# A four-block transformer kernel: the identity loaded on ScalarE's queue, half of the first feed-forward layer moved into the attention's tail, and the last norm of that block moved behind the retention's first rotations

## The diff under test

It has three parts.

1. The load of the identity is issued first on ScalarE's DMA queue, and no longer as the seventh on SyncE's. GpSimd sets `v` to one before it waits for the identity, and not after its eight copies.
2. In the attention's last unit the output projection of the first tile is one group of scores earlier. The root of that tile's norm is made by GpSimd (a power of -0.5, in `inverse_root`), no longer by ScalarE's Sqrt and a reciprocal. The turn of the tile goes in between the last scores, its copy to VectorE, and the four matmuls of `spread_out` with their Relus are done at the end of the attention, between the last applications of V and the last unit's inverses. The next block begins with the output projection of the other half.
3. The norm of the second tile is taken apart: its statistics stand behind the first rotations, its root is GpSimd's, its last step stands behind the first `decay_q`, its turn behind the first `products`, its copy behind the first `read_flip`. ScalarE calls Sqrt and Silu once each on one column, ahead of their first real use.

```diff
-    TAIL_BANKS, PROJECT_AT = 2, ALONE + 2 * GH
+    TAIL_BANKS, PROJECT_AT, TURN_FIRST_AT = 2, ALONE + GH, ALONE + 7 * GH
...
-                if k == 0:
-                    sp.dma_start(identf[:], io["ident"]).then_inc(ident_loaded, 16)
...
+            nc.gpsimd.memset(v[:], 1.0).then_inc(ones_set, 1)
             pool.wait_ge(ident_loaded, 16)
...
+                if u == UNITS - 1:
+                    pool.wait_ge(half_set, 1)
+                    pool.wait_ge(stats_ready, 1)
+                    inverse_root(nc.gpsimd, mean_var, shifted[:], minus_half[:], inverse[:], shift_done, 1, inverse_ready)
...
+            act.dma_start(identf[:], io["ident"]).then_inc(ident_loaded, 16)
             act.dma_start(bias[:], io["bias0"]).then_inc(bias_loaded, 16)
...
-            act.wait_ge(eps_set, 1)
-            act.wait_ge(stats_ready, 1)
-            nc.scalar.activation(deviation[:], mean_var[:, :, 1], ACT.Sqrt, bias=eps[:, 0:1]).then_inc(deviation_ready, 1)
+            def relu(f):
+                act.wait_ge(hidden_done, f + 1)
+                nc.scalar.activation(hidden[:, f], hidden_ps[f], ACT.Relu, bias=held["b1"][:, f:f + 1])
+
+            relu(0)
             read_out(UNITS - 1)
-            act.wait_ge(x1_turned, 1)
-            nc.scalar.activation(x1t[:, 0], turn_ps, ACT.Copy)
+            for f in range(1, INTER // P):
+                relu(f)
...
-            dve.wait_ge(deviation_ready, 1)
-            norm_apply(nc.vector, y1, lambda c: x1[:, 0, c:c + 1], deviation[:], inverse[:], mean_var, norm_chain, Count(), normed)
+            dve.wait_ge(inverse_ready, 1)
+            norm_apply(nc.vector, y1, lambda c: x1[:, c:c + 1], inverse[:], mean_var, normed)
+            dve.wait_ge(x1_turned, 1)
+            nc.vector.tensor_copy(x1t, turn_ps).then_inc(x1t_ready, 1)
...
+            def spread_out(f):
+                if f == 0:
+                    pe.wait_ge(x1t_ready, 1)
+                if f == 2:
+                    pe.wait_ge(probs_ready, SCORES)
+                nc.tensor.matmul(hidden_ps[f], held["w1"][:, f * P:(f + 1) * P], x1t, start=True, stop=True).then_inc(hidden_done, 1)
...
-                                if 0 <= n - PROJECT_AT < CPT * GH:
+                                if n - PROJECT_AT < CPT * GH:
                                     project_first((n - PROJECT_AT) // GH)
+                                if n - TURN_FIRST_AT in range(GH):
+                                    turn_first()
+            spread_out(0)
             for part in range(2):
                 apply(UNITS - 1, CPB - 1, part)
+            spread_out(1)
             flip_last_sums()
-            turn_first()
+            spread_out(2)
             spread_last_inverses()
+            spread_out(3)
...
+def inverse_root(pool, mean_var, shifted, minus_half, inverse, shift_done, count, done):
+
+    pool.tensor_scalar(shifted, mean_var[:, :, 1], EPS, 1.0, ALU.add, ALU.mult).then_inc(shift_done, 1)
+    pool.wait_ge(shift_done, count)
+    pool.tensor_tensor(inverse, shifted, minus_half, ALU.pow).then_inc(done, 1)
...
+        act.wait_ge(eps_set, 1)
+        nc.scalar.activation(ready_tables[:, 0:1], eps[:], ACT.Sqrt)
+        root(0)
+        act.wait_ge(turned[0], 1)
+        nc.scalar.activation(x1t[:], turn1_ps, ACT.Copy).then_inc(x1t_ready, 1)
+        root(1)
+        nc.scalar.activation(ready_tables[:, 1:2], eps[:], ACT.Silu)
+        for f in range(FB):
+            act.wait_ge(h_done, f + 1)
+            nc.scalar.activation(h[:, f], h_ps[:, f], ACT.Relu, bias=b1[:, f:f + 1]).then_inc(h_ready, 1)
+        read_turn2(0)
+        return lambda: read_turn2(1)
...
-        spread_out(0)
         for c in range(CPT):
...
-        spread_out(1)
+        for f in range(FB):
+            nc.tensor.matmul(h_ps[:, f], w1[:, f * P:(f + 1) * P], x1t[:], start=True, stop=True).then_inc(h_done, 1)
         turn(1, 0, 1)
         gather_in(1)
         between()
-        pe.wait_ge(x2t_ready, 1)
-        turn(1, 1, 2)
+
+        def last_turn():
+            pe.wait_ge(x2t_ready, 1)
+            turn(1, 1, 2)
+
+        return last_turn
...
         start(0, 1, wo_done, xb_ready, 1)
-        norm_stats(nc.vector, y1, stats[0], mean_var[0], chain[0], Count(0), stats_ready[0], passed)
-        finish(0, 1, 1, 0)
-        for t in range(TILES):
-            start(1, t, y_done, x1b_ready, t + 1)
-            norm_stats(nc.vector, y2, stats[1], mean_var[1], chain[0], Count(t + 1), stats_ready[1], passed)
-            finish(1, t, t + 1, t + 1)
+        norm_stats(nc.vector, y1, stats[0], mean_var[0], chain, Count(0), stats_ready[0], passed)
+        finish(0, 1, 1)
+        start(1, 0, y_done, x1b_ready, 1)
+        norm_stats(nc.vector, y2, stats[1], mean_var[1], chain, Count(1), stats_ready[1], passed)
+        finish(1, 0, 1)
+        start(1, 1, y_done, x1b_ready, 2)
+        return lambda: norm_stats(nc.vector, y2, stats[1], mean_var[1], chain, Count(2), stats_ready[1], passed), lambda: finish(1, 1, 2)
...
+                if c == 0:
+                    last_root()
+                    keep_last_x2()
...
             read_flip(0, 1)
+            read_last_turn2()
...
             for z in range(2):
                 rope(0, 0, z)
+            last_stats()
             decay_q(0, 0)
+            last_apply()
...
                 products(c)
+                if c == 0:
+                    last_turn()
```

More of the change, by code:

```diff
@@ L121, in attend @@
         wo_ps, turn_ps = max_ps[:, 2], max_ps[:, 3]
-        xb, y1, x1, x1t = held["xb_first"], held["y1"], held["x1"], held["x1t"]
+        xb, y1, x1, x1t, hidden = (held[n] for n in ("xb_first", "y1_first", "x1_first", "x1t_first", "h_first"))
+        hidden_ps = [wo_ps, turn_ps, score_ps[:, 0], score_ps[:, 1]]
         stats, mean_var = sb("b_stats", [P, CPT, 6]), sb("b_mean_var", [P, CPT, 2])
-        deviation, inverse, eps = sb("b_deviation", [P, CPT]), sb("b_inverse", [P, CPT]), sb("b_eps", [P, 1])
+        shifted, inverse, minus_half = sb("b_shifted", [P, CPT]), sb("b_inverse", [P, CPT]), held["minus_half"]
         w_high, w_low = held["w_high"], held["w_low"]
@@ L158, in attend @@
         attended_ready = sem("b_attended_ready")
-        eps_set, xb_ready, wo_done, y_ready, passed = sem("b_eps_set"), sem("b_xb_ready"), sem("b_wo_done"), sem("b_y_ready"), sem("b_passed")
-        stats_chain, norm_chain, stats_ready = sem("b_stats_chain"), sem("b_norm_chain"), sem("b_stats_ready")
-        deviation_ready, normed, x1_turned = sem("b_deviation_ready"), sem("b_normed"), sem("b_x1_turned")
+        half_set, xb_ready, wo_done, y_ready, passed = sem("b_half_set"), sem("b_xb_ready"), sem("b_wo_done"), sem("b_y_ready"), sem("b_passed")
+        stats_chain, shift_done, stats_ready = sem("b_stats_chain"), sem("b_shift_done"), sem("b_stats_ready")
+        inverse_ready, normed, x1_turned = sem("b_inverse_ready"), sem("b_normed"), sem("b_x1_turned")
+        x1t_ready, hidden_done = sem("b_x1t_ready"), sem("b_hidden_done")
         block = ctx.enter_context(nc.Block())
@@ L299, in _ @@
                                       by_head).then_inc(place_ready, 1)
-            nc.gpsimd.memset(v[:], 1.0).then_inc(ones_set, 1)
-            nc.gpsimd.memset(eps[:], EPS).then_inc(eps_set, 1)
+            nc.gpsimd.memset(minus_half[:], -0.5).then_inc(half_set, 1)
             for i in range(len(SIDES)):
@@ L576, in turn_first @@
                 for c in range(CPT):
-                    done = nc.tensor.transpose(turn_ps[:, c * P:(c + 1) * P], x1[:, 0, c], identf[:])
+                    done = nc.tensor.transpose(turn_ps[:, c * P:(c + 1) * P], x1[:, c], identf[:])
                 done.then_inc(x1_turned, 1)
+            def spread_out(f):
[4 more added lines that the diff above has]
+                nc.tensor.matmul(hidden_ps[f], held["w1"][:, f * P:(f + 1) * P], x1t, start=True, stop=True).then_inc(hidden_done, 1)
             def flip_last_sums():
@@ L657, in norm_stats, with norm_apply @@
     last.then_inc(done, 1)
-def norm_apply(dve, y, out, deviation, inverse, mean_var, chain, chained, done):
-    dve.reciprocal(inverse, deviation).then_inc(chain, 1)
-    dve.wait_ge(chain, chained.next())
+def inverse_root(pool, mean_var, shifted, minus_half, inverse, shift_done, count, done):
+    pool.tensor_scalar(shifted, mean_var[:, :, 1], EPS, 1.0, ALU.add, ALU.mult).then_inc(shift_done, 1)
+    pool.wait_ge(shift_done, count)
+    pool.tensor_tensor(inverse, shifted, minus_half, ALU.pow).then_inc(done, 1)
+def norm_apply(dve, y, out, inverse, mean_var, done):
     for c in range(CPT):
@@ L666, in norm_apply, with project_out_and_ffn @@
     last.then_inc(done, 1)
-def project_out_and_ffn(nc, ctx, held, ps, turn2_ps):
+def project_out_and_ffn(nc, ctx, held, ps, turn2_ps, eps, eps_set, passed):
     FB = INTER // P
@@ L686, in project_out_and_ffn @@
     x2b, x2t, gb = held["x2b"], held["x2T"], held["gn_b"]
-    eps = sb("c_eps", [P, 1])
     attended, x = held["attended"], held["residual"]
```

(80 more changed lines are left out.)

## The computation

```python
# x: 4 batches x 1024 tokens x 128, float32
x = layernorm(x + attention(x))          # 16 heads of 8, rotary, softmax, out @ wo.T + bo
x = layernorm(x + ffn(x))                # relu(x @ W1 + b1) @ W2 + b2, 128 -> 512 -> 128
x = layernorm(x + retention(x))          # 8 heads of 128, rotary on 64 dims, silu(Q), silu(K), silu(V),
                                         # decaying causal mask, sum of heads, group norm
x = layernorm(x + coupled_rotation(x))   # three cycles of a small network
```

## Baseline

| | |
|---|---|
| median of 3 runs | 406.19 us (405.76 to 441.46) |
| profiled execution, its own time | 406.33 us |
| its span, slowest core (core 4) | 404.5 us (the cores: 395.9 to 404.5) |
| PE, DVE, ACT, POOL busy in the span | 360.0, 258.5, 248.7, 76.9 us |
| stretch 0 to 10.30 us | PE busy 7.04, granted TensorE clock 1.00 |
| stretch 10.30 to 21.10 us | PE busy 7.91, granted clock 0.68 |
| stretch 60 to 212 us (attention) | PE busy 147.29, ACT 127.32, DVE 120.41, clock 0.98 |
| stretch 226 to 259 us (end of attention to first rotations) | PE busy 26.91, clock 0.90 |
| stretch 259 to 275 us | PE busy 14.25, clock 0.89 |
| stretch 275 to 345 us (retention) | PE busy 70.00, clock 1.00 |

### One profiled run, no edit

How to read it: one execution, slowest core, us unless ns; L and a number is a source line. 1 busy time by engine, 2 the same in 40 slices (tenths; PEclk the granted TensorE clock), 3 DMA queues, 4 the chain that set the end, 5 groups by cost and what they waited for, 6 DMA issues and landing times. The chain is left out here.

```text
span 404.5 us, 6765 instructions; the slowest of 8 cores (395.9 to 404.5 us)
## 1 busy us (share of the span) xinstructions
PE 360.0 (89%) x2570; PEld 208.5 (52%) x2570; DVE 258.5 (64%) x459; ACT 248.7 (61%) x477; POOL 76.9 (19%) x100
## 2 busy tenths in 40 slices
PE   6787799699999999999999798599999999985970
PEld 2344333233333333333343486489999999973630
DVE  0888989489999999999301333544435653885346
ACT  1299178488888888888989324544453457542342
POOL 1621100001010306120101203432232242412000
PEclk9699979799999999999999699899999999995555
DMA  7100084100000000000000000000000000000000
GB/s 178 43 0 0 5 260 122 54 28 4 18 14 15 18 5 27 3 28 4 29 5 26 2 0 0 0 2 2 0 2 1 2 2 1 2 0 2 1 0 26
DMA packets 10552, 9.38 MB, mean 23 GB/s; under 512 B 4920, under 2 KB 7640, under 8 KB 10392
## 3 DMA queue, kind: packets, MB, share of 16 engines
q1 hardware_dynamic: 10376, 8.96, 7.7%
q10 hardware_dynamic: 144, 0.00, 0.0%
HBM read 8.45 MB, written 0.32 MB: 22 GB/s over the span
## 5 line engine op out<-in xcount | busy, mean ns | idle before, releaser
L439 DVE TENSOR_REDUCE b_half_max<-b_max_ps 128x2 f32<-128x1024 f32 x128 | 151.2, 1217 | 18.6 <-PE b_max_ps L506 18.4
L381 ACT ACTIVATE b_early<-b_score_ps 128x512 f32<-128x512 f32 x240 | 130.4, 601 | 30.7 <-PE b_score_ps L631 21.2
L631 PE MATMUL b_score_ps<-b_q,b_k 64*128 64x512 f32 x240 | 89.4, 459 | 3.6 <-DMA b_q<-b_shift_t 3.6
L506 PE MATMUL b_max_ps<-b_k,b_q 64*128 64x512 f32 x256 | 84.7, 469 | 4.3 <-DVE b_half_max L439 3.1
L558 PE MATMUL b_out_ps<-b_early,b_v 128*9 128x256 f32 (+1 forms) x888 | 77.9, 423 | 2.0 <-ACT b_outs L351 1.1
L631 PEld LDWEIGHTS b_score_ps<-b_q,b_k 64*128 64x128 f32 x240 | 37.5, 191 | 58.4 <-ACT b_early L381 46.6
L506 PEld LDWEIGHTS b_max_ps<-b_k,b_q 64*128 64x128 f32 x256 | 34.7, 191 | 13.9 <-DVE b_half_max L439 8.8
L291 POOL TENSOR_TENSOR held_attended<-b_outs,a_xt 128x512 f32<-128x512 f32 x7 | 8.9, 1276 | 152.3 <-DMA a_xt<-inverse_rows 152.3
L558 PEld LDWEIGHTS b_out_ps<-b_early,b_v 128*9 128x9 f32 x888 | 13.2, 88 | 43.2 <-issue 21.7
L973 ACT ACTIVATE d_qkv<-d_ps 128x256 f32<-128x256 f32 x32 | 12.0, 384 | 29.6 <-DVE d_by_sin L1048 29.6
L1136 DVE SCALAR_TENSOR_TENSOR d_state<-d_state,held_keep,d_ps 128x512 f32<-128x512 f32 x14 | 10.5, 748 | 30.7 <-PE d_ps L1218 29.7
(11 more groups left out here) (196 smaller groups left out, 513.2 us busy)
## 6 DMA issues: line engine op xcount, KB each, us to landing
a_xt<-inverse_rows SPq DMA_DIRECT2D x7, 256.0 KB
held_wqkv<-in_wqkv SPq DMA_DIRECT2D x1, 1536.0 KB, 8.8
a_xt<-in_xT SPq DMA_DIRECT2D x2, 256.0 KB, 4.0
b_early<-in_cos SPq DMA_DIRECT2D x2, 256.0 KB, 6.5
b_early<-in_sin SPq DMA_DIRECT2D x2, 256.0 KB, 7.0
b_q<-b_shift_t SPq DMA_DIRECT2D x32, 4.0 KB
held_w<-in_w SPq DMA_DIRECT2D x2, 256.0 KB, 9.0
held_residual<-in_x SPq DMA_DIRECT2D x1, 512.0 KB, 4.0
```

What stands on the lines that cost most here:

```text
L381: nc.scalar.activation(probs[:, n % PROBS], scores_of(n), ACT.Exp, scale=float(1.0 / np.sqrt(np.float32(HD)))).then_inc(probs_ready, 1)
L439: nc.vector.tensor_reduce(half_max[:, u % 2, qb, keys, at - 1:at + 1], max_ps[:, bank - 1:bank + 1], AX.X, ALU.max).then_inc(max_read, 1)
L506: nc.tensor.matmul(max_ps[:, m % MAX_BANKS], q[rows_of(hh), pair_of(j, hh), first:first + P], k_[rows_of(hh), pair_of(j, hh), keys * N:(ke ...
L631: nc.tensor.matmul(scores_of(n), k_[rows_of(h), pair_of(j, h), kb * P:(kb + 1) * P], q[rows_of(h), pair_of(j, h), half * N:(half + 1) * N] ...
```

## A guess before measuring

Waits between engines were taken to bound three stretches outside the attention's loop and the full retention. Terms: 1.1 + 3.3 - 0.4 + 3.2 + 0.7 - 0.7 - 0.6 = 6.6 us; 406.2 becomes 399.6 us, range 397 to 403.

## Measured

The kernel now needs 2.5% less time.

The changed kernel took 395.87 us (median of 5 runs, 394.51 to 396.53) against 406.19 us for the kernel before (median of 3 runs, 405.76 to 406.43): 10.3 us less, a ratio of 0.9745 with a 95% interval of 0.9716 to 0.9774. The forecast was 399.6 us with a range of 397 to 403: the direction was right, the size too small by 3.7 us. In some executions the cores of one die were slower than the other's, which makes the whole 7 to 35 us longer, and they are left out of every time and ratio here (with its two of that kind the kernel before has a median of 406.43 us; its profiled execution, at 406.33 us, shows 402.0 us against 397.2 in the medians of the two dies).

A forecast was written before the change was run, and what follows sets the result against it.

The forecast's parts named there:

- the price of the clock: Attention's tail and retention's begin: 0.7 us of half clock spared at the latter; projection may inherit half clock, 3.3 net.
- The start: Kernel's start: with the identity early the sine table decides, and VectorE's second product comes about 1.1 us sooner.
- The first tile's turn amid the last scores: Attention's last scores: the turn of the first tile adds 0.4 us to them.
- The first layer moved into the tail: Attention's tail: table load and 5.45 us layer leave the path, block ends about 1.1 us later; 3.3 us net gain.
- Silu's early table load: Between the root and the second tile's Relus: the table load now stands there and costs 0.7 us.
- The norm behind the rotations: Retention's begin: rotations directly follow the projections, so TensorE's first turn comes some 3.2 us sooner.
- The clock behind the wait for the first flip: Retention's begin: TensorE's shorter idle time should spare 0.7 us of half clock.
- The last turn in TensorE's full time: Retention's begin: the last turn moves from idle into full TensorE time, costing 0.6 us.
- The rival, GpSimd's power as a stop: Both norms: power takes several us, blocking TensorE and GpSimd's work; with the clock falling, 408 us; no separate chance given.

## Review

### Why the prediction was right in its direction and too small in its size

The main cause of the 10.3 us (406.19 us before, 395.87 after) is that two waits of TensorE, in the attention's tail and ahead of the retention's first flip (the first turn of q and k), were filled or shortened. In the mean of the cores the last product of the retention started 9.7 us sooner. Of this 2.3 us are work and a table load taken off the path in the tail (10.09 us before and 7.75 after on a core whose clock never fell there), 3.4 us the shorter wait for the flip, 0.9 us the start, and 4.3 us TensorE's clock, which had fallen to half and now stayed full: 2.5 us in the tail and 1.8 behind the flip. New costs took back 1.2 us. With the clock alone held in both places, by matmuls whose results nobody reads and with nothing moved, the kernel before took 399.41 us in one execution (405.94 and 406.49 without them), and its last retention product came 4.35 us sooner.

The step that failed is the price of the clock. The forecast counted 0.7 us for it behind the flip, and in the tail it took back about 1 us of the layer's slow 5.45 us because the output projection might inherit the half clock (5.45 less 1.1 for a later block end leaves 4.35, and it counted 3.3). Measured were 1.8 us behind the flip and 2.5 in the tail. The rest of the sum came out within 0.4 us a term.

- **The start, forecast 1.1 us: held in the trace, not resolved in the time.** The second product of VectorE started at 10.12 us instead of 11.23 (mean of the cores), and the first exponential 0.94 us sooner. The forecast had the sine table decide; on seven cores the cosine table set the beginning, and on four of them a wait of 0.17 to 0.55 us for the sine table followed. With the identity put back in the changed kernel that product started at 10.86 us and the time was 396.8 us instead of 395.9, a distance no larger than the spread between runs and chips.
- **The first tile's turn amid the last scores, forecast minus 0.4: not contradicted.** First to last exponential took 0.28 us longer in the mean, but single cores lie between 165 and 171 us in both kernels, so this says little.
- **The first layer moved into the tail, forecast 3.3 us net: 4.84 measured in that stretch; a term that failed.** The forecast let the tail's block end 1.1 us later, and let the output projection inherit half clock. The first came, at equal clock: from the last exponential to the next block it was 6.58 us on a core of before that had kept its clock, and 7.75 after. But on the slowest core of before it was 7.51 us, as the 32 matmuls that spread the inverses took 1.93 us at half clock and not 1.08; this part of the clock's price the forecast left out. The second did not come: the projection ran in 3.8 us. On that slowest core the stretch went from 12.80 to 7.75 us, 1.75 more than forecast, which is the 1.05 us held back for the projection and the 0.85 us of the inverses, less 0.15. The layer's matmuls lie just where TensorE had been idle, so they hold the clock for what follows. With the layer put back the kernel took 400.88 us and the stretch 12.43; with it put back but the four matmuls also left in the tail, unread, 398.96 us and 10.57, and the same layer 3.67 us instead of 5.40. So of the 4.7 us of this stretch 1.9 are the clock and 2.8 the work.
- **Silu's early table load, forecast minus 0.7: minus 0.36.** The load took 1.28 us and delayed the first of the four Relus by about as much. But without it the Relus follow TensorE's matmuls 0.86 us apart, and with it they run back to back at 0.60 us and catch up most of the delay. The Trainium skill, "ScalarE: Activation LUTs", section "What ACT_TABLE_LOAD costs", gives 1283 ns for the load and about 2.66 us in all with a drain; here the load agrees, and the next activation began 0.02 us behind it, so the measurement decides for 1.3 us.
- **The norm behind the rotations, forecast 3.2 us sooner: 3.36, held.**
- **The clock behind the wait for the first flip, forecast 0.7 us: 1.8; the other term that failed.** With the norm put back, the stretch from the first flip to the last product took 101.21 us, and with 16 unread matmuls in the wait 99.39. In the kernel with the wait the six projections behind the first flip took 0.63 to 0.78 us each instead of 0.39 to 0.48. The forecast assumed that a shorter wait would still cost part of the full clock; it cost none.
- **The last turn in TensorE's full time, forecast minus 0.6: minus 0.5** (99.89 us in that stretch in the changed kernel against 99.39 with the turn in the wait and the clock held).
- **The rival, GpSimd's power as a stop: refuted.** It took 1.04 us for 128x4 and 1.03 the second time; VectorE waited 1.51 and 1.20 us for it, and TensorE 0.22 us at the first turn. What the second one could hold back lies within the 0.5 us of the line above.

Put back one at a time, the three parts cost 5.0, 4.6 and 0.9 us by the median times. That their sum of 10.5 is near 10.3 proves little, as each distance is from a kernel on another chip. The device time is that of the slowest core, and no term of the forecast stands for the scatter of the cores. That core stood 2.9 to 7.5 us above the mean of the cores in six executions of the kernel before, and 2.3 to 4.0 in five of the changed one, so it gained more than the mean. The tail is one source of this scatter: it took 10.1 to 14.5 us before and 7.75 on all cores after. It isn't the whole reason. In the profiled pair the slowest core gained 11.8 us, 2.5 more than the mean, and nearly all of that lies ahead of the last exponential, where the cores scatter in both kernels. How much the slowest core owes to the tail's scatter stays open.

The Trainium skill, "TensorE: Matmul & The Clock Gate", section "Part 1: The HAM clock gate", says that an idle array's clock is 1.2 GHz and a busy one's 2.4. The traces agree: windows that lie within one level show a granted clock of 0.50 or 1.00, and in the slowest core's first layer of the kernel before, weight loads of successive 128x512 passes in 32-bit floats are 0.85 us apart while the clock is low and 0.43 us behind its rise:

```profile
231.24 0.34 PEld L781 LDWEIGHTS d_ps<-held_wqkv,held_w 128*128 128x128 f32 x1 [0.52 <-issue]
232.09 0.34 PEld L781 LDWEIGHTS d_ps<-held_wqkv,held_w 128*128 128x128 f32 x1 [0.52 <-issue]
...
233.39 0.19 PEld L781 LDWEIGHTS d_ps<-held_wqkv,held_w 128*128 128x128 f32 x1 [0.24 <-issue]
233.82 0.19 PEld L781 LDWEIGHTS d_ps<-held_wqkv,held_w 128*128 128x128 f32 x1 [0.24 <-issue]
```

### What to carry to other kernels

Read the granted clock of every core in the windows behind each wait of TensorE, and not the mean clock of the slowest core: here the wait for the first flip cost its own length, and 1.8 us again in what came behind it at half clock. Work that must be done anyway paid twice when it was moved into such a wait (2.3 us of path and 2.5 of clock in the tail); to learn what the clock alone is worth, fill the wait with unread matmuls and leave everything else as it was.

### What the runs showed that was not expected

- The same program on the same chip lost the clock in the attention's tail on six cores and kept it on two, with TensorE busy for 2.27 us of a 4 us window on a core that kept it and 2.30 us on one that lost it. So the same stretch took from 10.1 to 14.5 us on different cores. No run shows what decides on which cores the clock falls.
- The last stage of the kernel (the coupled rotation) took 43.9 us on most cores and 41.0 on one or two, in the profiles of six of the eight kernels; in the other two all cores took 43.9. In the profile of before, core 0 had granted clocks of 0.61, 0.71, 0.63 and 0.50 there (41.0 us) and core 1 0.76 and then 0.50 (43.9 us). No run here looked into it.
- VectorE's last step of the first tile's norm took 2.08 us in the attention's tail, while GpSimd multiplied beside it for 1.27 us; the same four instructions took 1.11 us when GpSimd did less. It wasn't followed up.
